# First attention's opening laid out on chip, second attention's scores in two float32r passes

### Which function is being tuned?

```
x = x + L0_xattn(layernorm(x), ctx, ctx, mask)   # 16 heads of width 16, masked softmax
    q = heads(x Wq' + bq); k = heads(ctx Wk' + bk); v = heads(ctx Wv' + bv)
    p = softmax(q k' / 4 - 10000 (1 - mask)); out = p v
x = x + L0_ffn(layernorm(x))                     # 2 of 16 experts for each token, 2 shared experts
x = x + L1_xattn(layernorm(x), ctx, ctx)         # one head, query and key width 64
    z = sigmoid((x Wq' + bq)(ctx Wk' + bk)' / 8); out = z (ctx Wv' + bv)
x = x + L1_ffn(x)                                # quantized weights and activations
```

### Which lines change?

In the first attention the norm of the first tokens, their load and the query projection come ahead. The first query piece and the keys of the first head group (pieces of 512 columns) are laid out by head on chip: two float32r matmuls with 0/1 selector matrices (`sel`) bring the parts to the partitions of `k_aug`/`q_aug`, and ScalarE and VectorE copy one half each. Other head groups go through DRAM as before, behind the first maxima. The chunks of step 0 take key columns outermost, and the remaining projections, layouts, transposes and norms are spread between them in parts. Ones and mask rows are placed for the first two pairs first, for the rest later. The value bias leaves TensorE: GpSimd adds it to the tokens instead. In the second attention the keys are held as high part (partitions 0 to 63) and low part (64 to 127), the queries as high part twice and low part once, so a score is two float32r matmuls instead of one float32 matmul. VectorE makes the low parts.

```diff
+SLOTS_PARTS = 5
+CTX_CUTS = (0, BANK, 2 * BANK, S)
 REST_AFTER = {qt: (qt - 1, qt) for qt in range(1, QT, 2)}
 CHUNKS = [chunk for qt in range(QT) for chunk in
-          [("whole", qt, pair, par, k) for pair in range(HG // 2) for k in range(WHOLE) for par in range(2)] +
+          [("whole", qt, pair, par, k) for k in range(WHOLE) for pair in range(HG // 2) for par in range(2)] +
...
-        parts = [m.sb(f"parts{i}", [P, 2, BANK], F32R) for i in range(4)]
+        parts = [m.sb(f"parts{i}", [P, 2, BANK], F32R) for i in range(SLOTS_PARTS)]
+        sel = {w: m.sb(f"sel_{w}", [P, 2, HG // 2, 2, 4, W], F32R) for w in "kq"}
...
+        def lays(j):
+            return [("lay", j, pair) for pair in range(HG // 2)]
+
+        FILLS = pieces(0, 1) + turns(0) + pieces(FIRST_Q, 2, 3) + lays(FIRST_Q) + lays(0)
         BEFORE_MAX = len(FILLS)
-        late_q = [("piece", j) for j in range(EARLY, len(PIECES))]
-        late_v = [("value", t) for t in range(KT)]
+        LAID_FIRST = sum(f[0] == "lay" for f in FILLS)
+        FILLS += [f for j in range(1, FIRST_Q) for f in lays(j)]
+        FILLS += pieces(FIRST_Q + 1) + turns(1) + pieces(FIRST_Q + 2, FIRST_Q + 3) + turns(2) + \
+            pieces(FIRST_Q + 4, FIRST_Q + 5) + turns(3)
...
+        LATE = [(n, c) for n in range(BEFORE_MAX, len(FILLS)) for c in (range(DC) if FILLS[n][0] == "piece" else [None])]
+        LATE_AT = [i * (len(CHUNKS) - 2) // len(LATE) for i in range(len(LATE))]
+        CONSUME_AFTER = 2
+
+        def late_parts(c):
+            return [part for part, at in zip(LATE, LATE_AT) if at == c]
+
+        def late_consumed(c):
+
+            done = {n: at for (n, _), at in zip(LATE, LATE_AT)}
+            return [n for n, at in done.items() if at + CONSUME_AFTER == c or c == len(CHUNKS) - 1 and at + CONSUME_AFTER > c]
+
+        STATS_AT, NORM_AT = {7: 2, 13: 3}, {10: 2, 18: 3}
+        ROOT_BEFORE = {FILLS[BEFORE_MAX]: 1, ("piece", FIRST_Q + 2): 2, ("piece", FIRST_Q + 4): 3}
...
+        def laid_rows(n, par):
+
+            _, j, pair = FILLS[n]
+            which = PIECES[j][0]
+            n0, n1 = piece_cols(j)
+            skip = new_from(j)
+            at = HALF_PE * par
+            cols = slice(n0 + skip, n1)
+            to = k_aug[at:at + ROWS_PROD, pair, cols] if which == "k" else q_aug[at:at + ROWS_PROD, 0, pair, cols]
+            return to, bank[n % 4][at:at + ROWS_PROD, skip:n1 - n0]
...
+            for i in range(len(CTX_CUTS) - 1):
+                cut = slice(CTX_CUTS[i], CTX_CUTS[i + 1])
+                sp.dma_start(ctxT[:, :, cut], ctx[:, :, cut]).then_inc(ctx_in[i], 16)
...
+            sp.wait_ge(made, ONES)
+            set_ones(sp, FIRST_PAIRS, rows_in)
+            set_query_ones(sp, rows_in)
             for g in range(1, NORM_GROUPS):
-                load_tokens(g)
+                load_tokens(sp, g)
...
+            sp.wait_ge(mask_split, MASK_IN + 3)
+            set_masks(sp, FIRST_PAIRS, rows_in)
...
-            for j in range(FIRST_K + 1):
+            for j in ORDER_PIECES[0:FIRST_Q + 1]:
                 store_piece(j)
-            for j in range(FIRST_K):
+            for j in range(FIRST_Q + 1):
                 stored(j)
-            load_keys(0)
-            stored(FIRST_K)
-            load_queries(0)
+            load_keys(1)
             load_queries(1)
-            store_piece(FIRST_K + 1)
-            load_keys(1)
-            for j in range(FIRST_K + 2, EARLY):
-                store_piece(j)
-            stored(FIRST_K + 1)
+            store_piece(FIRST_Q + 1)
+            sp.wait_ge(rows_in, 16 * 8)
+            set_ones(sp, LATER_PAIRS, rows_in)
+            set_masks(sp, LATER_PAIRS, rows_in)
...
+            for t in range(NT):
+                pool.tensor_tensor(x_tok[:, t, :], x_tok[:, t, :], bv[:, :], ALU.add).then_inc(made, 1)
...
+                elif kind == "lay":
+                    _, j, pair = FILLS[n]
+                    which = PIECES[j][0]
+                    n0, n1 = piece_cols(j)
+                    pe.wait_ge(split_done, nth_piece(j))
+                    for i in range(2):
+                        last = pe.matmul(b[:, 0:n1 - n0], sel[which][:, i, pair, :, :, :].rearrange("p b r w -> p (b r w)"),
+                                         parts[j % SLOTS_PARTS][:, i, 0:n1 - n0], start=(i == 0), stop=(i == 1))
...
-                    last = pe.matmul(b[0:rows, 0:D], ones[0:1, 0:rows], bv[:, :], start=False, stop=True)
...
+            laid = 0
             for c in range(len(CHUNKS)):
+                needed = LAID_FIRST + HG // 2 * (CHUNKS[c][4] if CHUNKS[c][0] == "whole" else WHOLE)
+                if needed > laid:
+                    pe.wait_ge(laid_act, needed)
+                    pe.wait_ge(laid_dve, needed)
+                    laid = needed
                 pe.wait_ge(ring_free, c + 1)
                 max_chunk(ring[c % BANKS], 0, c)
-                for n in late_fills(c):
-                    projection_fill(n)
+                for n, part in late_parts(c):
+                    if FILLS[n] == ("value", 0):
+                        pe.wait_ge(wv_in, 32)
+                    projection_part(n, part)
...
+            load_tokens(act, 0)
+            act.dma_start(mask_i[:, :], a["mask"]).then_inc(mask_split, 16)
+            act.dma_start(wq[:, :, :], a["wqT"].rearrange("(c p) n -> p c n", p=P)).then_inc(wq_in, 16)
+            act.dma_start(bq[:, :], a["bq"].rearrange("(c p) -> p c", p=P), allow_slow_non_contiguous=True).then_inc(wq_in, 16)
+            act.wait_ge(mask_split, MASK_IN)
+            act.activation(mask_raw, mask_i[:, :], ACT.Copy, scale=MASK_RAW, bias=-MASK_RAW).then_inc(mask_split, 1)
+            norm.on_scalar(act, 0)
+            act.wait_ge(mask_split, MASK_IN + 1)
+            act.activation(mask_hi[:, :], mask_raw, ACT.Copy).then_inc(mask_split, 1)
+            act.wait_ge(made, SEL_ZERO)
+
+            heads = ident[:, 0:HG * W].rearrange("p (a b w) -> p a b w", a=HG // 2, b=2)
+            for which, taken in (("k", PARTS_K), ("q", PARTS_Q)):
+                for r, i in enumerate(taken):
+                    act.activation(sel[which][:, i, :, :, r, :], heads, ACT.Copy).then_inc(sel_set, 1)
...
+                    to, rows = laid_rows(n, 0)
+                    act.activation(to, rows, ACT.Copy).then_inc(laid_act, 1)
...
+            take_stats(0)
+            norm.normalize(dve, x_tok, 0)
+            for n in range(BEFORE_MAX):
+                take_fill(n)
+            take_stats(1)
+            norm.normalize(dve, x_tok, 1)
             for c in range(len(CHUNKS)):
                 dve.wait_ge(ring_ready, c + 1)
                 reduce_chunk(ring[c % BANKS], 0, c)
-                for n in late_fills(c):
-                    if by_dve(FILLS[n]):
-                        split_piece(FILLS[n][1])
+                for n in late_consumed(c):
+                    take_fill(n)
+                if c in STATS_AT:
+                    take_stats(STATS_AT[c])
+                if c in NORM_AT:
+                    norm.normalize(dve, x_tok, NORM_AT[c])
...
-        qT, kT = m.sb("qT_1", [P, N]), m.sb("kT_1", [P, S])
+        kT = m.sb("kT_1", [P, S], F32R)
+        q_both, q_rest = m.sb("q_both", [P, N], F32R), m.sb("q_rest", [P, N], F32R)
...
-                    last = pe.matmul(b[0:QK, 0:n1 - n0], wk[:, c, :], ctxT[:, c, n0:n1], start=(c == 0), stop=(c == DC - 1))
+                    last = pe.matmul(b[:, 0:n1 - n0], wk[:, c, :, :].rearrange("p a n -> p (a n)"), ctxT[:, c, n0:n1],
+                                     start=(c == 0), stop=(c == DC - 1))
...
-                pe.matmul(z_bank_of(i, t)[0:rows, 0:ZQ], kT[:, t * P:t * P + rows], qT[:, bass.ds(b * ZQ, ZQ)],
-                          start=True, stop=True).then_inc(z_ready, 1)
+                out, keys = z_bank_of(i, t)[0:rows, 0:ZQ], kT[:, t * P:t * P + rows]
+                pe.matmul(out, keys, q_both[:, bass.ds(b * ZQ, ZQ)], start=True, stop=False)
+                pe.matmul(out, keys, q_rest[:, bass.ds(b * ZQ, ZQ)], start=False, stop=True).then_inc(z_ready, 1)
...
-                    act.activation(qT[0:QK, g * BANK:(g + 1) * BANK], q_bank[0:QK, :], ACT.Identity, bias=bq[:, 0:1]
-                                   ).then_inc(q_copied, 1)
-
-            act.wait_ge(qin, 32)
+                    act.activation(q_both[:, g * BANK:(g + 1) * BANK], q_bank[:, :], ACT.Identity, bias=bq[:, 0:1]
+                                   ).then_inc(q_hi, 1)
...
+            for f in range(FILLS_K):
+                n0, n1 = f * BANK, min(S, (f + 1) * BANK)
+                dve.wait_ge(k_hi, f + 1)
+                low = kT[QK:P, n0:n1]
+                dve.scalar_tensor_tensor(low, bank[f % 4][QK:P, 0:n1 - n0], bk[QK:P, 0:1], low.bitcast(F32),
+                                         ALU.add, ALU.subtract).then_inc(bank_free, 1)
+
+            def lower_queries(g):
+                cols = slice(g * BANK, (g + 1) * BANK)
+                dve.wait_ge(q_hi, g + 1)
```

(82 more changed lines are left out.)

229 lines of the change are left out of this document (122 added, 107 removed).

### Where does the old version spend its time?

The page is one execution under the profiler, slowest core; times in us unless marked ns, Lnnn a source line. Parts: engine busy times, 40 slices in busy tenths (PEclk is TensorE's granted clock), DMA queues, the critical chain, the costliest instruction groups (busy, mean ns, idle before and its releaser), DMA issues. The chain is left out here.

```text
span 1441.8 us, 21352 instructions
## 1 busy us (share of the span) xinstructions
PE 1302.8 (90%) x8162; PEld 725.8 (50%) x8162; DVE 820.5 (57%) x1692; ACT 700.0 (49%) x940; POOL 104.4 (7%) x109
## 2 busy tenths in 40 slices
PE   5297999999999999999789999799999979999546
PEld 2143434444444444443346546577777747788314
DVE  1356669999999999996255652111111145122696
ACT  2112457777777777778720101022222215345497
POOL 3000000000000000000100036000000043000300
PEclk9596569999999999999889999899999998999869
DMA  6950000000000000000180012344444335000001
GB/s 187 199 113 30 1 13 12 13 13 13 13 13 13 13 13 13 13 2 2 41 317 1 0 37 81 106 162 132 161 164 153 102 71 57 1 0 0 19 0 59
DMA packets 55310, 84.72 MB, mean 59 GB/s; under 512 B 8283, under 2 KB 34780, under 8 KB 54717
## 3 DMA queue, kind: packets, MB, share of 16 engines
q1 hardware_dynamic: 52156, 75.21, 17.6%
q0 software_dynamic: 3072, 8.39, 3.1%
HBM read 58.59 MB, written 24.25 MB: 57 GB/s over the span
## 5 line engine op out<-in xcount | busy, mean ns | idle before, releaser
L606 DVE TENSOR_REDUCE max_part<-ring 128x1 f32<-128x512 f32 x768 | 478.5, 684 | 60.3 <-PE ring L395 58.7
L584 ACT ACTIVATE probs<-scores 128x1024 f32<-128x1024 f32 (+1 forms) x416 | 421.3, 1025 | 130.8 <-PE scores L427 122.1
L427 PE MATMUL scores<-q_aug,k_aug 52*128 52x512 f32 (+1 forms) x832 | 298.2, 472 | 5.5 <-DMA q_aug<-max_rows 3.3
L395 PE MATMUL ring<-k_aug,q_aug 50*128 50x512 f32 x768 | 293.0, 476 | 1.1 <-DVE max_part L606 0.9
L441 PE MATMUL acc<-probs,values 128*32 128x256 f32 (+1 forms) x3328 | 277.8, 408 | 2.2 <-ACT acc_sb L572 0.5
L395 PEld LDWEIGHTS ring<-k_aug,q_aug 50*128 50x128 f32 x768 | 125.9, 197 | 167.9 <-DVE max_part L606 132.5
L1421 DVE TENSOR_TENSOR ehidden<-esilu,egu 128x320 f32<-128x320 f32 x64 | 31.2, 488 | 205.3 <-ACT esilu L1384 205.3
L1325 PE MATMUL egu<-slot_rowsT,ew 128*128 128x320 f32 x512 | 143.5, 439 | 1.0 <-DMA ew<-in_ew 1.0
L441 PEld LDWEIGHTS acc<-probs,values 128*32 128x32 f32 (+1 forms) x3328 | 67.5, 110 | 139.4 <-issue 92.5
L427 PEld LDWEIGHTS scores<-q_aug,k_aug 52*128 52x128 f32 (+1 forms) x832 | 119.9, 190 | 23.9 <-ACT probs L584 14.5
L947 PE MATMUL gu<-tokT,sw_sb 128*128 128x512 f32 x256 | 119.4, 611 | 4.4 <-DVE hidden L1039 4.3
(11 more groups left out here) (235 smaller groups left out, 1196.9 us busy)
## 6 DMA issues: line engine op xcount, KB each, us to landing
ew<-in_ew SPq DMA_DIRECT2D x48, 512.0 KB, 4.8
q_aug<-q_parts SPq DMA_DIRECT2D x96, 64.0 KB, 2.3
slots_in<-zeros SPq DMA_DIRECT2D x4, 1280.0 KB, 14.6
k_aug<-k_parts SPq DMA_DIRECT2D x24, 200.1 KB, 9.8
q_parts<-parts SPq DMA_DIRECT2D x8, 512.0 KB, 2.8
slot_rows<-slots_in SPq DMA_DIRECT2D x32, 128.0 KB, 4.2
slots_out<-y_sb SPq DMA_DIRECT2D x32, 128.0 KB, 1.7
k_parts<-parts SPq DMA_DIRECT2D x6, 512.0 KB, 10.7
```

What stands on the lines that cost most here:

```text
L395: last = pe.matmul(b[:, :], q_aug[at:at + ROWS_MASKED, slot, pair, qt * P:(qt + 1) * P], k_aug[at:at + ROWS_MASKED, HG // 2 * g + pair, k ...
L427: last = pe.matmul(scores[pair][0:rows, par, :], k_aug[at:at + ROWS_ALL, HG // 2 * g + pair, t * P:t * P + rows], q_aug[at:at + ROWS_ALL, ...
L584: act.activation(probs[slot][0:rows, 2 * pair:2 * pair + 2, :], scores[pair][0:rows, :, :], ACT.Exp, scale=SCORE_SCALE).then_inc(score_fre ...
L606: dve.tensor_reduce(part[:, qt, 2 * pair + par, k:k + 1], b[:, :], AX.X, ALU.max).then_inc(ring_free, 1)
```

### How fast was the old version?

| what | value |
|---|---|
| median of 3 runs | 1446.05 us (1442.57 to 1450.15) |
| profiled execution, its own time | 1443.67 us |
| its span | 1441.8 us |
| PE busy (TensorE) | 1302.8 us, 90% |
| DVE busy (VectorE) | 820.5 us, 57% |
| ACT busy (ScalarE) | 700.0 us, 49% |
| POOL busy (GpSimd) | 104.4 us, 7% |
| mean DMA rate | 59 GB/s |

### What was predicted before the run?

The prediction took TensorE, where the change acts first, as bound by the way through DRAM, and the second attention as TensorE-bound. Its terms, 44 - 3 + 19 - 4 = 56 us, gave 1390 us, range 1355 to 1415.

### What happened to the run time?

Run time went down by 2.8%.

The changed kernel took 1409.55 us (median of 4, 1394.61 to 1424.31) against 1445.28 us of the kernel before (median of 4, 1442.57 to 1450.15); the ratio is 0.9715, with a 95% interval of 0.9631 to 0.9799. The ratios here leave out disturbed executions, so they are not exactly the quotient of the medians. The profiled execution of the changed kernel is the longest of the four: 1424.31 us, span 1422.3 us, mean granted clock 0.92. The shortest, 1394.61 us, had 0.953.

The account below looks back on a forecast made before the run.

Parts of the forecast that it names:

- The start of the chunks: First attention's opening: first maximum chunk starts at 26 us instead of 69.7 us, taking 44 us off the start.
- The stretch from first chunk to placed maxima: First attention: 59 us instead of 56 us, 3 us lost, with TensorE and VectorE nearly level at 52 to 55 us.
- The score in the second attention: Two one-pass float32r matmuls take about 0.21 us instead of 0.43 us, saving 19 us over some 91 key tiles.
- The stall by VectorE's new work: Second attention: queries' low parts delay the norm of the last tokens, ScalarE stalls on its root, 4 us back.
- The slow stretch behind the gap: Half clock behind the gap ahead of step 0's scores stays; without it the gain could be 30 us more.
- The way to a slower kernel: Opening all at half clock and a far longer slow stretch eat all 56 us, ending at 1455 us; slower: 0.02.

Follow-up runs that it names:

- the first four experiments: Kernel before with second attention's change alone (ratio 1.0019) or opening reordered alone (0.9936); changed kernel with late parts two at a time (0.9913) or eight gap-filling matmuls (0.9724).
- couples and filled gap: Changed kernel with late parts two at a time behind every second chunk and eight matmuls keeping TensorE busy ahead of step 0's scores: 1401.37 us, ratio 0.9759.

### Why was the prediction right, and where it was off?

The prediction was 1390 us, in a range of 1355 to 1415 us; measured were 1409.55 us. The direction held, and the gain was 36 us for the forecast 56. That the time lies inside the range is in part luck: on another chip six runs of the same kernel had a median of 1420.26 us, beside 1451.14 us of the kernel before.

The main cause of the gain is the start of the first attention's maxima. Their first chunk starts at 26.9 us instead of 69.7 us. Moving later projections and transposes behind the chunks, with all keys and queries still taken through DRAM, gave 18.6 us of these 42.8 us (first chunk at 51.2 us). TensorE still waited 24.34 us for queries from DRAM there; the layout on chip, together with earlier loads, removes that wait. Behind the start 23.4 us are given back, so the first score of step 0 comes 19.4 us earlier. The second attention adds 8 us. In the profiled pair the two make 27 us, and 7.4 us of that are lost again in the steps of the first attention, where 96 us at half clock instead of 78 us account for them. So the spans are 19.5 us apart; the medians are 36 us apart, mostly because the profiled execution of the changed kernel was its longest (1424.31 us at a clock of 0.92), while the others had 0.938 to 0.953.

Step by step:

- **The start of the chunks** was forecast at 26 us, from projections, transposes, a query piece and layout matmuls; it was 26.9 us. The size was right, though not each part of it: TensorE began at 11.4 us instead of 7.8 us, as the selectors were not ready, and the layout took eight matmuls and not six.
- **The stretch from first chunk to placed maxima** was forecast at 59 us (56 us before); it was 79.7 us. This is the step that failed, and it alone is as large as the missing 20 us. The forecast had VectorE and TensorE nearly level at 52 to 55 us of work each. VectorE was busy for 53.36 us, as forecast; TensorE for 75.85 us, so TensorE set the length and its term was too small. Two causes are seen. The first is that 27 us of the stretch ran at half clock, which can cost up to 13.5 us; in the kernel before it was 16 us, so this makes up to 6 of the 23.4 us by which the stretch grew. The second is that the change put a projection part behind nearly every chunk and so took apart the pairs of chunks: two chunks side by side on different halves of the rows hold TensorE for 0.43 us together, one alone for 0.42 us. For 24 such pairs that is up to 10 us at full clock, an estimate. With the parts placed two at a time behind every second chunk, TensorE was busy for 60.68 us and the same stretch took 71.5 us at the same mean clock. The other 7 us and more are by elimination the work moved into the stretch, priced at 3 us in the forecast; no experiment took that work out.
- **The score in the second attention** was forecast to save 0.21 us in each key tile; it saves 0.19 us (1.29 to 1.10 us), as each of the two passes takes 0.12 us where they follow each other. Over the second attention TensorE is busy for 149.32 us instead of 168.90 us, 19.6 us less for a forecast of 19 us. This step held.
- **The stall by VectorE's new work** was forecast at 4 us, through the root of the last token group. It came elsewhere, through the root of the second group: VectorE idles 7.58 us in front of the new step until ScalarE has the high part, then ScalarE waits 5.70 us for VectorE and TensorE 5.53 us for ScalarE, at the very start. It comes with the second attention's part alone as well (4.65 us of TensorE). With smaller waits further on, TensorE is busy for 120.52 of 128 us from 1196 to 1324 us. In all TensorE idles 11.6 us more than before, for the forecast 4 us, so the second attention gained 8 us by the trace and not 15 us. Two profiles with the old scores took 177.6 and 181.7 us for it, six with the new ones 169.6 to 172.5 us.
- **The slow stretch behind the gap** was forecast to stay; it stays in every profile of this study. What the forecast did not know is that its length is not fixed: the same changed kernel came back to full clock at 205 us in one execution and at 134 us in another. That is why its runs lie between 1389 and 1436 us. The forecast took this for a feature of the kernel and not for a draw, but its range covers the outcome. The way to a slower kernel, 1455 us with all 56 us lost, was added up wrongly (that would be 1446 us), and it did not come.

How much of the 36 us is the change and how much the clock: in six more runs of the changed kernel and eleven of the kernel before on one chip, medians differ by 31 us (the 95% interval of the ratio, 0.9578 to 0.991, allows 13 to 61 us), and runs at equal mean clock by 15 to 23 us. An equal mean clock is not quite an even comparison, and on the whole favours the kernel before: it spends some 36 us at half clock in its opening (7.8 to 69.7 us at a mean of 0.71), where TensorE is busy for only 27.31 of 61.90 us and the slow clock costs little. The marks of the traces, 19.4 and 8 us, give 27 us. Taking a fixed share of each run's half-clock time off its time (see the last section) leaves 23 us. By these four readings the change is worth 15 to 31 us, an estimate; the rest of what was measured is the draw of the clock.

### What carries over to other kernels?

A wait taken out at the front is worth only what its stretch behind doesn't take back: add up the moved work for the engine that bounds that stretch, at the clock that the profile grants there. Put filler work between short matmuls in blocks, and keep neighbours that use different halves of the rows together: at one part behind each chunk a turn took 1.48 us, in couples 1.18 us. When VectorE gets a new step, look first at what that step itself waits for, and then at which ScalarE instruction waits for the VectorE work behind it in program order. Here the step took 0.74 us but stood 7.58 us waiting for its input, and that cost TensorE 5 us.

### What did the runs show of the hardware?

In the dense steps behind the gap ahead of step 0, the granted clock fell to 0.50. It stayed there in one kernel with TensorE busy for 76.00 of 76 us, and one and the same program came back after 28 us in one execution (106 to 134 us) and after 98 us in another (107 to 205 us). 0.50 and 1.00 are the chip's 1.2 and 2.4 GHz. "TensorE: Matmul & The Clock Gate" of the Trainium skill, Part 1, says under What's actually happening that the moment of the change differs from run to run with where the first matmul lands; it puts the difference at about half a microsecond. The runs here agree that it differs, but by some 70 us, and there the measurement decides. Keeping TensorE busy through the gap moved the fall from 107 us to 116 us and did not prevent it. What brings the clock back stays open.

Within one kernel the time follows the time spent at half clock. Take 0.345 of the half-clock time (time times twice what the mean clock lacks of 1) off each time. This slope is fitted within each kernel to the first runs of the changed kernel, the seven of the kernel before beside the first four experiments, and the runs of those experiments; with the later runs of these two kernels in the fit as well it is 0.37. The six runs with couples and filled gap, which are in neither fit, then fall to 1338 to 1340 us, though they were measured from 1395.66 to 1412.60 us. The eleven later runs of the kernel before fall to 1366 to 1376 us, the seven earlier ones to 1365 to 1374 us, and the ten of the changed kernel to 1340 to 1352 us; on average changed and before are 23 us apart. The runs of one kernel still differ by up to 12 us, as half clock costs little where TensorE waits. Comparing kernels whose clock differs from run to run, this says more than a median of four.
